# Dispatch of an expert layer: logits computed in the norm ahead, the table of tokens with its operands exchanged, more idle products

## The chip, the cores and the metric

The kernel runs on one core of one Trainium2 chip. The metric is the device time of the whole program in microseconds. The engines are named as in the profile: PE (TensorE's products; PEld its weight loads), DVE (VectorE), ACT (ScalarE), POOL (GpSimd), SP (the engine that issues the direct transfers). PE's granted clock has two levels in this trace, 1.00 (2.4 GHz) and 0.50 (1.2 GHz).

## The reference

4 x 1024 tokens of width 128 pass through four layers. Each layer is a modulated layer norm, a mixer (Mamba, head attention with a latent, linear attention, window attention), a second modulated norm and a feed-forward part. The feed-forward part of layer 0 mixes slots; those of layers 1, 2 and 3 are mixtures of experts with 16, 8 and 7 routed experts, two experts for each token. The routing of layer 1 is:

```
logits = xt @ Wg.T + bg
top_vals, top_idx = jax.lax.top_k(logits, TOPK)          # TOPK = 2
rw = jax.nn.softmax(top_vals.astype(jnp.float32), axis=-1)
out = jnp.einsum('teh,te->th', out_e, cw)                # cw: rw at the two chosen experts
```

Layer 2 routes without the bias. Layer 3 applies one more layer norm with weights of its own ahead of the routing, and an expert takes no more than a fixed number of tokens. All is float32.

## The kernel before

The activations stay on chip, features on partitions, tokens along the free dimension: `x_t` and `h_t` are 128 x 4096. Work goes by tiles of 512 tokens (`TILE`, `NT` = 8 of them) or of 128 (`KT` = 32). The program is a row of stages. A stage is an `nc.Block()` with one list of instructions per engine; the engines meet at its end, and within it wait for each other by semaphores. An engine works its list strictly in the written order.

**The norm** (`stage_norm`, L210 to L283). Per tile of 512: PE multiplies with the centering matrix (L239), ACT squares (L257), PE multiplies with the matrix of 1/128 (L244) to get the variance, ACT takes logarithm (L264) and exponential (L269), DVE multiplies (L278) and applies scale and shift (L281) into `h_t`. PE runs `center` two tiles ahead of `variance`. An f32 product shows as two MATMUL and two LDWEIGHTS records, a transpose as one.

**The dispatch** (`stage_dispatch`, L313 to L533) runs three times, as r1 (16 experts), r2 (8) and r3 (7). In its block:

- PE computes the logits: 32 products with 128 tokens of `h_t` stationary and the 16, 8 or 7 router columns moving (L382). Then it transposes `h_t` into rows of tokens, eight groups of four (L390); ACT copies each group out (L419) and SP stores it to memory (L374). Then come the counts: for each of the two choices a product with ones and one with an upper triangle (L395, L396). Then `E - 2` products whose result nobody reads (L400, "idle products" below). Last the table of tokens.
- DVE reads the logits (L465 or L467), finds the two best experts and their one-hot `hots` (L469 to L476), waits for the counts (L480), and works out the slot `dest` of each of the 64 x 128 (choice, token) pairs, split into `low` (0 to 127) and `high` (the block).
- The table of tokens, `token[slot in block, block]`, is a sum of 64 outer products: for each column g of pairs, `hot_low[:, g]` (128 pairs x 128 slots) and `hot_high[:, g]` (128 pairs x `NB` blocks, holding the token's number at its block). `NB` is 80, 72 and 21. `hot_low` is the stationary operand, `hot_high` the moving one (L410), and all 64 add up in one tile of PSUM. The operands come in eight chunks of eight in the order of `ORDER`: `hot_low` always from DVE (L512), `hot_high` from DVE (L518, four chunks), ACT (L426 and L431, three) or POOL (L440, one).
- DVE's list ends with the index and gates (L521 to L525), in r1 and r2 the expert of each block (L527 to L531), and then the copy of the table out of PSUM (L533). The next stage's gathers read it. SP asks for the next stage's weights after the eighth store (`prefetch`).

The norm ahead of r1 and r2 is called from `build` (`adaln(c, 1, ...)`, `adaln(c, 2, ...)`), the one ahead of r3 at the head of `stage_moe3` (L1120).

Of the kernel before, what the change touches and what calls it, by code (L numbers as in the profile page):

```python
# [209 lines left out]
def stage_norm(c, src, dst, scale, shift, sync=None, pool_=None):  # L210
# [5 lines left out]
    with ExitStack() as s:  # L216
# [5 lines left out]
        var_ps = s.enter_context(nc.psum_tensor(f"ln_var_ps{call}", [P, 4, TILE], F32))  # L222
# [5 lines left out]
        with nc.Block() as block:  # L228
# [6 lines left out]
            def _(pe):  # L235
# [6 lines left out]
                def variance(t):  # L242
                    pe.wait_ge(ln["sq"], base + t + 1)
                    nc.tensor.matmul(var_ps[:, t % 4, :], c.mean_w[:, :], sq[:, t % 2, :], start=True,  # L244
                                     stop=True).then_inc(ln["var"], 1)
                center(0)
                center(1)
                for t in range(NT):
                    variance(t)
                    if t + 2 < NT:  # L250
                        center(t + 2)

            @block.scalar
            def _(act):
# [7 lines left out]
                for t in range(NT):  # L262
                    act.wait_ge(ln["var"], base + t + 1)
                    nc.scalar.activation(lv[:, t % 4, :], var_ps[:, t % 4, :], ACT.Ln,  # L264
# [22 lines left out]
def adaln(c, layer, k_shift, k_scale, sync=None, pool_=None):  # L287
    stage_norm(c, c.x_t, c.h_t,
               lambda t: c.mod[:, layer, k_scale, bass.ds(t, 1)],
               lambda t: c.mod[:, layer, k_shift, bass.ds(t, 1)], sync, pool_)  # L290
# [22 lines left out]
def stage_dispatch(c, tag, experts, index, gates, token, prefetch, of_block=None, logits_bias=False, capacity=None,  # L313
# [11 lines left out]
    ORDER = (4, 0, 5, 1, 3, 6, 2, 7)  # L325
    both = [P, 2, KT, E]
    full = [P, KT, E]
    small = [P, KT]
    with ExitStack() as s:
# [6 lines left out]
        def sem(name):  # L336
            return s.enter_context(nc.semaphore(f"{tag}_{name}"))

        wr, slot = c.router_w[tag], c.slot_numbers
        number = c.numbers[:, 0, PAIRS:] if by_row else c.numbers[:, 0, 0:PAIRS]  # L340
# [13 lines left out]
        lg_ps, token_ps = psum("lg_ps", full), psum("token_ps", [P, TILE])  # L354
        pre_ps, tot_ps, tr_ps = psum("pre_ps", [P, 2, TILE]), psum("tot_ps", [P, 2, TILE]), psum("tr_ps", [P, 2, TILE])
        (logits, turned, rows_ready, rows_out, step, ex_ready, ex_done, hots_done, counted, dest_ready, low_done,
         high_pool, high_dve, high_act, away, token_done) = (sem(n) for n in (
             "logits", "turned", "rows_ready", "rows_out", "step", "ex_ready", "ex_done", "hots_done",
             "counted", "dest_ready", "low_done", "high_pool", "high_dve", "high_act", "away",
             "token_done"))  # L360
# [8 lines left out]
        with nc.Block() as block:  # L369
# [10 lines left out]
            def _(pe):  # L380
                for k in range(KT):
                    mm = nc.tensor.matmul(lg_ps[:, k, :], c.h_t[:, k * P:(k + 1) * P], wr[:, :],  # L382
                                          start=True, stop=True)
                mm.then_inc(logits, 1)
# [7 lines left out]
                for k in range(2):  # L392
# [3184 lines left out]
```

## Time and profile before

| | |
|---|---|
| median of three timed runs | 2416.64 us (2411.74 to 2428.04) |
| the profiled execution | 2403.21 us, span 2401.3 us, mean granted clock 0.885 |
| PE busy | 1935.0 us, 81% of the span |
| PEld busy | 1202.7 us, 50% |
| DVE busy | 1382.9 us, 58% |
| ACT busy | 901.6 us, 38% |
| POOL busy | 1026.5 us, 43% |

A busy share counts time with an instruction in the engine; a product at half the clock counts as busy for twice as long. The page's view of the span in 40 slices shows the granted clock and DMA beside the busy tenths. A query by stretches gives each engine's busy time, the clock and the share of DMA between two times; a timeline lists instructions merged in order of time, with the idle time ahead of each and what ended it. `(x128)` is a count of records.

### The profile page before, as it was taken

To read this page: it belongs to the slowest core of one execution; us is meant where nothing else is said; L and a number is where in the kernel's file an instruction comes from. 1 tells how busy PE (TensorE), PEld (TensorE's weight loads), DVE (VectorE), ACT (ScalarE), POOL (GpSimd) and SP (SyncE) were. 2 spreads that over 40 slices of the span, in tenths; PEclk is the share of its full clock that TensorE was granted. 3 is DMA by queue.
4 is the path that set the end of the run, shared out by engine and by line. 5 is a ranking of instruction groups with operands and counts; after the bars stand their busy time and mean duration, and the time that the engine had idled before them with its cause. 6 is when DMAs were issued, how large, how long until landed. Compare 5 with 4: busy or idle time off the path is not lost. (4 is left out here: it accounts for less than half of the span.)

```text
span 2401.3 us, 32563 instructions
## 1 busy us (share of the span) xinstructions
PE 1935.0 (81%) x11854; PEld 1202.7 (50%) x11921; DVE 1382.9 (58%) x1997; ACT 901.6 (38%) x1675; POOL 1026.5 (43%) x692
## 2 busy tenths in 40 slices
PE   4788888867699898878883598778856999868799
PEld 2333333322227666647562266578752566527554
DVE  0489898997653378867452366533224566634134
ACT  1656564534221322233231333535444344453221
POOL 0658586863000088831765433157773011101420
PEclk9999999999896689986996799769988899975899
DMA  5334343441100000002242100211143466403111
GB/s 175 124 120 153 123 150 124 141 148 44 72 1 1 4 1 1 1 1 89 75 86 65 31 1 2 105 30 51 49 98 82 114 164 164 111 22 140 29 60 62
DMA packets 99577, 180.71 MB, mean 75 GB/s; under 512 B 18316, under 2 KB 65307, under 8 KB 95226
## 3 DMA queue, kind: packets, MB, share of 16 engines
q1 hardware_dynamic: 88861, 157.58, 20.5%
q0 software_dynamic: 10560, 21.04, 3.7%
q8 instruction: 98, 1.61, 0.3%
q14 instruction: 58, 0.48, 0.1%
HBM read 139.88 MB, written 38.90 MB: 74 GB/s over the span
## 5 line engine op out<-in xcount | busy, mean ns | idle before, releaser
L3121 POOL TENSOR_TENSOR ma_dbu<-ma_dtu,ma_bsb 128x1024 f32<-128x1024 f32 x128 | 301.1, 2359 | 115.7 <-DVE ma_state L3159 115.7
L3159 DVE TENSOR_TENSOR_SCAN ma_state<-ma_da_ps,ma_dbu 128x1024 f32<-128x1024 f32 x128 | 292.2, 2283 | 66.1 <-ACT ma_da_ps L2968 65.7
L2836 PE MATMUL ma_y_ps<-ma_hc,ident 128*128 128x512 f32 x512 | 246.1, 603 | 1.1 <-DVE ma_hc L3168 1.1
L2968 ACT ACTIVATE ma_da_ps<-ma_dt,ma_a 128x512 f32<-128x512 f32 x256 | 169.5, 685 | 165.7 <-DVE ma_state L3159 165.5
L1432 POOL TENSOR_TENSOR h_pr<-h_q,h_kd 128x1408 f32<-128x1408 f32 x32 | 86.8, 2715 | 295.7 <-ACT h_vd L1523 295.0
L3168 DVE TENSOR_TENSOR ma_hc<-ma_state,ma_c_ps 128x1024 f32<-128x1024 f32 x128 | 156.1, 1220 | 16.7 <-PE ma_c_ps L2821 11.4
L2836 PEld LDWEIGHTS ma_y_ps<-ma_hc,ident 128*128 128x128 f32 x512 | 98.5, 192 | 84.5 <-issue 64.2
L2578 DVE TENSOR_REDUCE L3a_neg<-L3a_mx_ps 128x4 f32<-128x512 f32 x128 | 88.0, 688 | 91.0 <-PE L3a_mx_ps L2409 90.7
L2821 PE MATMUL ma_c_ps<-ma_bc,ma_pick 96*128 96x512 bf16 x256 | 78.8, 390 | 74.8 <-DVE ma_hc L3168 74.7
L2542 ACT ACTIVATE L3a_p<-L3a_st_ps 128x512 f32<-128x512 f32 x128 | 76.1, 596 | 138.9 <-PE L3a_st_ps L2435 138.6
L1470 PE MATMUL h_sc_ps<-h_pr,ident 128*128 128x256 f32 x512 | 120.8, 391 | 0.0
L440 POOL TENSOR_SCALAR r_hot_high<-slot_numbers,r_high,numbers 128x80 f32<-128x80 f32 (+2 forms) x24 | 34.0, 1435 | 181.4 <-DVE r_high L508 181.4
L1470 PEld LDWEIGHTS h_sc_ps<-h_pr,ident 128*128 128x128 f32 x512 | 100.1, 199 | 19.6 <-issue 6.4
L2821 PEld LDWEIGHTS ma_c_ps<-ma_bc,ma_pick 96*128 96x128 bf16 x256 | 19.3, 98 | 166.9 <-DVE ma_hc L3168 137.5
L944 POOL DMA_INDIRECT m_xs<-slots_sent,m_token x80 | 80.0, 1000 | 44.9 <-issue 23.2
L410 PE MATMUL r_token_ps<-r_hot_high,r_hot_low 128*128 128x80 f32 (+2 forms) x384 | 82.6, 408 | 16.8 <-DVE r_hot_high L518 16.8
L1438 POOL TENSOR_TENSOR h_pr<-h_e,h_vd 128x1280 f32<-128x1280 f32 x32 | 92.2, 2882 | 6.0 <-ACT h_e L1532 6.0
L410 PEld LDWEIGHTS r_token_ps<-r_hot_high,r_hot_low 128*128 128x128 f32 x384 | 82.1, 333 | 19.2 <-issue 19.2
L759 POOL DMA_INDIRECT m_xs<-slots_sent,m_from x72 | 71.4, 992 | 42.7 <-issue 21.6
L800 PE MATMUL m_h_ps<-m_xt,m_w1s 128*128 128x128 f32 x576 | 82.0, 289 | 6.9 <-issue 6.9
L615 PE MATMUL c_tr_ps<-ident,c_both 128*128 128x128 f32 x64 | 15.5, 388 | 87.0 <-DVE c_both L684 87.0
L768 POOL DMA_INDIRECT slots_back<-m_out,m_to x72 | 72.8, 1012 | 26.9 <-issue 20.9
(422 smaller groups left out, 4370.3 us busy)
## 6 DMA issues: line engine op xcount, KB each, us to landing
ma_bsb<-ma_b_rows SPq DMA_DIRECT2D x128, 512.0 KB, 3.6
m_w<-in_m_w SPq DMA_DIRECT2D x6, 2048.0 KB, 12.4
L3a_q<-L_q_parts SPq DMA_DIRECT2D x48, 192.0 KB
L3a_k<-L_k_parts SPq DMA_DIRECT2D x48, 192.0 KB
L_out<-L3a_o_sb SPq DMA_DIRECT2D x32, 256.0 KB, 3.6
slots_sent<-r_rows SPq DMA_DIRECT2D x24, 256.0 KB, 2.6
slots_back<-m_out SPq DMA_DIRECT2D x20, 256.0 KB, 2.3
spread<-zeros SPq DMA_DIRECT2D x4, 1024.0 KB, 10.5
```

The lines of the kernel that those rows point to most:

```text
L410: mm = nc.tensor.matmul(token_ps[:, 0:NB], hot_low[:, g, :], hot_high[:, g, :], start=(n == 0 and g == ch * CH), stop=(n == 7 and g == ch ...
L800: mm = nc.tensor.matmul(h_ps[:, n % 4, f * P:(f + 1) * P], w1s[:, n % 3, f * P:(f + 1) * P], xt[:, i % 2, u * P:(u + 1) * P], start=True, ...
L1432: return eng.tensor_tensor(pr1[:, n % 3, :, h0:h1, :], q.unsqueeze(3).to_broadcast(shape), kd[:, n % 4, :, :].unsqueeze(2).to_broadcast(sh ...
L1438: return eng.tensor_tensor(pr2[:, n % 2, h0:h1, :, :], e[:, n % 2, h0:h1, :].unsqueeze(2).to_broadcast(shape), v.unsqueeze(1).to_broadcast ...
L1470: mm = nc.tensor.matmul(sc_ps[:, n % 2, 0:HEADS * HEADS], c.ident[:, :], pr1[:, n % 3, d, :, :].rearrange("p h g -> p (h g)"), start=(d == 0),
L2578: nc.vector.tensor_reduce(neg[:, k // 4 % 2, :, k % 4:k % 4 + 1], mx_ps[:, k % 2, :].rearrange("p (h t) -> p h t", h=HG), AX.X, ALU.max, n ...
L2821: mm = nc.tensor.matmul(c_ps[:, t, :], pick[:, NS + j % NS, :], bc3[:, b % 2, part_of(t)], start=True, stop=True)
L2836: mm = nc.tensor.matmul(y_ps[:, t, :], c.ident[:, :], hc[:, n % 2, part_of(t)], start=False, stop=(j % NS == NS - 1))
L2968: mm = nc.scalar.activation(da_of(n)[:, t, :], dt[:, b % 2, h, part_of(t)], ACT.Exp, scale=a[:, j % NS, h:h + 1])
L3121: tt(dbu[:, n % 3, :], dtu[:, h, :], bsb[:, n % 4, :], ALU.mult).then_inc(S["dbu_ready"], 1)
L3159: nc.vector.tensor_tensor_scan(state[:, n % 2, :], da_of(n).rearrange("p t n -> p (t n)"), dbu[:, n % 3, :], 0.0, ALU.mult, ALU.add).then_ ...
L3168: tt(hc[:, n % 2, :], state[:, n % 2, :], c_ps[:, :, :].rearrange("p t n -> p (t n)"), ALU.mult).then_inc(S["hc_ready"], 1)
```

## The change

1. `stage_norm` takes a function `tensor_`. With it, PE runs `further(t)` for each tile: it waits until `h_t` of tile t is written and calls `tensor_(t)`. In the loop over tiles `further(t - 2)` stands behind `center(t + 2)`; the last two follow the loop. The variance gets three buffers of PSUM in place of four.
2. `stage_dispatch` takes the norm as an argument, and calls it with `logits_of`, which computes the four logit products of a tile. The dispatch block no longer computes logits. The norms ahead of r1, r2 and r3 are called this way.
3. The counts of the two choices stand behind the transposes of the fifth and eighth group (r1) or the third and sixth (r2, r3), not behind all eight.
4. `E + 2` idle products in place of `E - 2`.
5. The table: `hot_high` is stationary and `hot_low` moves, so PSUM holds `[block, slot]`. DVE copies it to SBUF, PE transposes it into `tr_ps`, and DVE copies it from there into `token`.

```diff
@@ stage_norm
+        VB = 3 if tensor_ else 4
...
+                def further(t):
+                    pe.wait_ge(ln["h"], base + t + 1)
+                    tensor_(t)
                 center(0)
                 center(1)
                 for t in range(NT):
                     variance(t)
                     if t + 2 < NT:
                         center(t + 2)
+                    if tensor_ and t >= 2:
+                        further(t - 2)
+                if tensor_:
+                    further(NT - 2)
+                    further(NT - 1)
@@ stage_dispatch
+    COUNT_AT = (4, 7) if E > 8 else (2, 5)
...
+        def logits_of(t):
+            for k in range(4 * t, 4 * t + 4):
+                mm = nc.tensor.matmul(lg_ps[:, k, :], c.h_t[:, k * P:(k + 1) * P], wr[:, :], start=True, stop=True)
+            if t == NT - 1:
+                mm.then_inc(logits, 1)
+        norm(logits_of)
...
-                for k in range(KT):
-                    mm = nc.tensor.matmul(lg_ps[:, k, :], c.h_t[:, k * P:(k + 1) * P], wr[:, :],
-                                          start=True, stop=True)
-                mm.then_inc(logits, 1)
+                def count(k):
+                    pe.wait_ge(hots_done, k + 1)
+                    flat = hots[:, k, :, :].rearrange("p k e -> p (k e)")
+                    nc.tensor.matmul(tot_ps[:, k, 0:KT * E], ones[:, :], flat, start=True, stop=True)
+                    nc.tensor.matmul(pre_ps[:, k, 0:KT * E], upper[:, :], flat, start=True,
+                                     stop=True).then_inc(counted, 1)
                 for q in range(NT):
...
                     mm.then_inc(turned, 1)
-                for k in range(2):
...
+                    if q in COUNT_AT:
+                        count(COUNT_AT.index(q))
                 pe.wait_ge(rows_ready, NT)
-                for k in range(E - 2):
+                for k in range(E + 2):
                     nc.tensor.matmul(tr_ps[:, k % 2, :], c.mean_w[:, :], c.h_t[:, 0:TILE], start=True, stop=True)
...
-                        mm = nc.tensor.matmul(token_ps[:, 0:NB], hot_low[:, g, :], hot_high[:, g, :],
+                        mm = nc.tensor.matmul(token_ps[0:NB, 0:P], hot_high[:, g, :], hot_low[:, g, :],
...
                 mm.then_inc(token_done, 1)
+                pe.wait_ge(table_ready, 1)
+                nc.tensor.transpose(tr_ps[:, 0, 0:NB], table[0:NB, :], c.ident[0:NB, 0:NB]).then_inc(table_turned, 1)
...
                 dve.wait_ge(token_done, 1)
-                done(nc.vector.tensor_copy(token[:, :], token_ps[:, 0:NB]))
+                nc.vector.tensor_copy(table[0:NB, :], token_ps[0:NB, 0:P]).then_inc(table_ready, 1)
+                dve.wait_ge(table_turned, 1)
+                done(nc.vector.tensor_copy(token[:, :], tr_ps[:, 0, 0:NB]))
```

## Rows read from the trace of the kernel before

**Rows 1.** The page, 40 slices of the span (60 us each), granted clock in tenths.

```profile
PEclk9999999999896689986996799769988899975899
```

**Rows 2.** Stretches of r1, then tables of r2 and r3, by engine.

```profile
core 0: us, PE busy (x) PEld busy (x) DVE busy (x) ACT busy (x) POOL busy (x), PEclk, DMA share, GB/s
1059.00:1071.00 12.00, 12.00 (x29) 4.89 (x27) 6.69 (x11) 11.41 (x20) 0.00 (x0) 1.00 0.00 1
1074.80:1087.70 12.90, 12.90 (x64) 12.90 (x65) 1.00 (x3) 1.23 (x1) 0.00 (x0) 0.53 0.00 1
1087.70:1092.50 4.80, 4.80 (x23) 4.08 (x24) 4.29 (x7) 2.40 (x5) 0.00 (x0) 0.50 0.44 124
1092.70:1096.70 4.00, 1.94 (x12) 1.07 (x11) 3.83 (x7) 2.09 (x4) 0.00 (x0) 1.00 1.03 287
1097.20:1109.30 12.10, 12.10 (x29) 5.08 (x27) 11.54 (x13) 0.00 (x0) 0.00 (x0) 1.00 0.72 276
1109.40:1114.40 5.00, 0.00 (x0) 0.01 (x1) 4.86 (x16) 3.05 (x11) 3.15 (x4) 0.87 0.00 0
1114.40:1142.00 27.60, 27.57 (x128) 27.37 (x128) 17.59 (x39) 11.71 (x38) 8.67 (x5) 0.50 0.00 1
1555.40:1582.80 27.40, 27.40 (x128) 27.27 (x128) 15.91 (x39) 11.32 (x38) 8.50 (x5) 0.50 0.06 26
2190.10:2217.40 27.30, 27.30 (x128) 27.27 (x128) 13.42 (x35) 9.39 (x37) 7.38 (x5) 0.50 0.27 116
```

**Rows 3.** Who waited for the tile of logits: us, times.

```profile
  DVE r_lg L467: 24.9, 2
  DVE r_lg L465: 11.9, 1
```

**Rows 4.** Timeline of r1, table: start, us, engine, line, what, idle time before.

```profile
1114.42 27.57 PE L410 MATMUL r_token_ps<-r_hot_high,r_hot_low 128*128 128x80 f32 x128 [5.09 <-DVE r_hot_high L518]
...
1125.84 1.94 DVE L518 TENSOR_SCALAR r_hot_high<-slot_numbers,r_high,numbers 128x80 f32<-128x80 f32 x8
...
1132.03 0.20 DVE L531 CAST m_of_block<-r_owner 128x80 int32<-128x80 f32 x1
...
1142.09 0.24 DVE L533 CAST m_token<-r_token_ps 128x80 uint32<-128x80 f32 x1 [9.86 <-PE r_token_ps L410]
```

**Rows 5.** Timeline of r2 and r3, end of the table.

```profile
1566.68 1.90 DVE L518 TENSOR_SCALAR r_hot_high<-slot_numbers,r_high,numbers 128x72 f32<-128x72 f32 x8
...
1582.98 0.23 DVE L533 COPY m_token<-r_token_ps 128x72 f32<-128x72 f32 x1 [11.43 <-PE r_token_ps L410]
...
2201.01 1.69 DVE L518 TENSOR_SCALAR r_hot_high<-slot_numbers,r_high,numbers 128x21 f32<-128x21 f32 x8
...
2217.59 0.18 DVE L533 COPY m_token<-r_token_ps 128x21 f32<-128x21 f32 x1 [13.97 <-PE r_token_ps L410]
```

**Rows 6.** Timeline of linear attention, loads of 128 columns at full clock.

```profile
1420.15 0.97 PEld L1842 LDWEIGHTS a_pj<-mean_w,a_sq 128*128 128x128 f32 x8 [2.00 <-DVE a_q L2044]
```

**Rows 7.** Timeline of r1's norm: its last tiles and what follows.

```profile
1067.43 1.02 PE L244 MATMUL ln_var_ps<-ln_sq,mean_w 128*128 128x512 f32 x2
...
1069.15 1.98 PE L244 MATMUL ln_var_ps<-ln_sq,mean_w 128*128 128x512 f32 x4
...
1073.70 0.55 DVE L281 TENSOR_SCALAR h_t<-ln_xn,mod 128x512 f32<-128x512 f32 x1
...
1088.00 0.69 DVE L465 TENSOR_TENSOR r_lg<-r_lg_ps,router_b 128x512 f32<-128x512 f32 x1 [11.91 <-PE r_lg_ps L382]
```

**Rows 8.** Timeline of r3, DVE at the counts.

```profile
2179.72 0.62 DVE L480 COPY r_tot<-r_tot_ps 128x448 f32<-128x448 f32 x1 [1.87 <-PE r_pre_ps L396]
```

**Rows 9.** Timeline of head attention, a lone product between DVE and ScalarE.

```profile
1050.27 0.29 DVE L1623 TENSOR_TENSOR h_on<-h_sum_ps,h_rden 128x128 f32<-128x128 f32 x1
...
1050.62 0.47 PE L1480 MATMUL h_y_ps<-ident,h_on 128*128 128x128 f32 x1 [3.48 <-DVE h_on L1623]
...
1051.13 0.59 ACT L1538 COPY h_y<-h_y_ps 128x512 f32<-128x512 f32 x1 [6.62 <-PE h_y_ps L1480]
```

More of the change, by code:

```diff
@@ L207, in _, with stage_norm @@
                 dve.wait_ge(step, 11 + LAYERS)
-def stage_norm(c, src, dst, scale, shift, sync=None, pool_=None):
+def stage_norm(c, src, dst, scale, shift, sync=None, pool_=None, tensor_=None):
     nc, base, call = c.nc, c.ln_calls * NT, c.ln_calls
@@ L243, in variance @@
                     pe.wait_ge(ln["sq"], base + t + 1)
-                    nc.tensor.matmul(var_ps[:, t % 4, :], c.mean_w[:, :], sq[:, t % 2, :], start=True,
+                    nc.tensor.matmul(var_ps[:, t % VB, :], c.mean_w[:, :], sq[:, t % 2, :], start=True,
                                      stop=True).then_inc(ln["var"], 1)
+                def further(t):
+                    pe.wait_ge(ln["h"], base + t + 1)
+                    tensor_(t)
                 center(0)
@@ L310, with stage_dispatch @@
 LIMIT, ALPHA = 7.0, 1.702
-def stage_dispatch(c, tag, experts, index, gates, token, prefetch, of_block=None, logits_bias=False, capacity=None,
+def stage_dispatch(c, tag, norm, experts, index, gates, token, prefetch, of_block=None, logits_bias=False, capacity=None,
                    per=None, by_row=False):
@@ L339, in stage_dispatch @@
         wr, slot = c.router_w[tag], c.slot_numbers
+        lg_ps, logits = psum("lg_ps", full), sem("logits")
+        def logits_of(t):
[4 more added lines that the diff above has]
+        norm(logits_of)
         number = c.numbers[:, 0, PAIRS:] if by_row else c.numbers[:, 0, 0:PAIRS]
@@ L353, in stage_dispatch @@
         rows = sb("rows", [P, KT, P])
-        lg_ps, token_ps = psum("lg_ps", full), psum("token_ps", [P, TILE])
+        table, token_ps = sb("table", [P, P]), psum("token_ps", [P, TILE])
         pre_ps, tot_ps, tr_ps = psum("pre_ps", [P, 2, TILE]), psum("tot_ps", [P, 2, TILE]), psum("tr_ps", [P, 2, TILE])
-        (logits, turned, rows_ready, rows_out, step, ex_ready, ex_done, hots_done, counted, dest_ready, low_done,
-         high_pool, high_dve, high_act, away, token_done) = (sem(n) for n in (
-             "logits", "turned", "rows_ready", "rows_out", "step", "ex_ready", "ex_done", "hots_done",
+        (turned, rows_ready, rows_out, step, ex_ready, ex_done, hots_done, counted, dest_ready, low_done,
+         high_pool, high_dve, high_act, away, token_done, table_ready, table_turned) = (sem(n) for n in (
+             "turned", "rows_ready", "rows_out", "step", "ex_ready", "ex_done", "hots_done",
              "counted", "dest_ready", "low_done", "high_pool", "high_dve", "high_act", "away",
-             "token_done"))
+             "token_done", "table_ready", "table_turned"))
         if not capacity:
@@ L1131, in stage_moe3, with norm @@
         loaded = sem("loaded")
+        def norm(logits_of):
+            stage_norm(c, c.h_t, c.h_t, lambda t: vec(c, "ln_g"), lambda t: vec(c, "ln_b"), tensor_=logits_of)
         def prefetch(sp):
@@ L1135, in prefetch @@
                 sp.dma_start(dst[:, :, :, :], ins[name]).then_inc(loaded, 16)
-        stage_dispatch(c, "r3", E, index, gates, token, prefetch, capacity=capacity, per=PER, by_row=True)
+        stage_dispatch(c, "r3", norm, E, index, gates, token, prefetch, capacity=capacity, per=PER, by_row=True)
         with ExitStack() as s2, nc.Block() as block:
```

20 lines of the change are left out of this document (6 added, 14 removed).

## The prediction

> **What bounds the kernel around the change.** I began with the clock line of the page [rows 1]: the granted clock of TensorE (PE) dips at the dispatches of the three expert layers (r1 about 1075 to 1142 us, r2 1525 to 1583, r3 2159 to 2218). The page's chain of waits covers only the last stretch of the program, so I went on with busy time and clock by stretch [rows 2]. Read down r1: the norm runs at 1.00 with PE busy all the time; the logits (L382) at 0.53, 12.9 us; the transposes (L390) start at 0.50 and are at 1.00 from 1092.7; the idle products (L400) run at 1.00; then PE does nothing for 5.0 us, and the table of tokens (L410) takes 27.6 us at 0.50, the lower level of 1.2 GHz, from its first to its last product. r2 and r3 do the same at 27.4 and 27.3 us.
>
> Then who waits. VectorE (DVE) waits for the logits 11.9 us in r1 and 24.9 us in r2 and r3 together, 36.8 in all [rows 3]. At the end DVE has all else done and waits for the table 9.86, 11.43 and 13.97 us, 35.3 in all [rows 4, 5]. Nothing of another engine covers either: the stage ends with DVE's copy L533, and the gathers of the next stage need what it writes. So at most 72 us lie here, two waits for PE in each dispatch, both at 1.2 GHz.
>
> **Part 1, logits inside the norm.** Removed: the 36.8 us. Added: 32 products in each norm, 64 passes (an f32 product shows as two records). Price of a pass with a 128-column stationary and few moving columns at the full clock: 8 of them in 0.97 us, 0.121 us each [rows 6]; at 1.2 GHz it is 12.9 / 64 = 0.20 us [rows 2]. In the norm the full clock holds and PE is the bound: 4 passes of 512 a tile, 1067.43 to 1069.15, is 1.72 us, with no idle time [rows 2, 7]. So what is added stands on the path. I take 0.121: a tile's four products cost 0.97 us. Five tiles' worth (0 to 4) come ahead of the last variance: 4.85 us later. From there to the last h tile ScalarE and DVE now go unhindered, some 0.4 us less than the 4.2 us of before (1070.01, half-way in the row of four, to 1074.25) [rows 7]: +4.5. The logits of the last tile follow it alone: 0.97 and a wake-up of 0.15: +5.6 us a norm, 16.9 in three. DVE's two or three settings ahead of L465 end 1.1 us into the stage in r1, and were always outside the 11.9. At the half-speed price, 0.20, the norm would grow by about 9.5 us; at half of the 1.2 GHz price, 0.10, by 4.6.
>
> The three var buffers instead of four cost nothing: the wait for sq of a tile already implies that ScalarE has read the variance three tiles back. That the norm now runs inside the stage function moves no DMA.
>
> **Part 2, counts between the transposes.** In r1 and r2 DVE's own chain already sets when the counts can start, so nothing is won. In r3 DVE waited 1.87 us for them behind the last transposes [rows 8]; the count now comes after the sixth tile: -0.9 us. The price is PE standing at a count while two tiles' transposes are queued behind it, and ScalarE's row copies, SP's stores and the weight loads behind those. All of them start several us earlier with the logits gone, and the weights are asked for over 20 us before they are used. Zero; if that cover went, 1 to 2 us in r2 and r3.
>
> **Part 3, four more idle products.** 4 x 2 x 0.43 = 3.4 us (12.1 us for 28 records at 1.00 [rows 2]). The 5.0 us in which PE was idle shrink to 1.6 in r1, about 1 to 2 in r2 and r3. The products end before the first operands of the table, so they cost zero on the path. If the clock is low when they start, they overrun by 2 to 3 us in r2 and r3; since the table is then ahead of its operands anyway, 1 to 2 us of that reach the end.
>
> **Part 4, the table turned round.** Still 64 products, 128 passes; the stationary is now 80, 72 or 21 columns and 128 columns move. Before, a pass took 27.57 / 128 = 0.215 us whether 80 or 21 columns moved [rows 2, 4]: the load of 128 columns set it. At 1.2 GHz 128 moving f32 columns take as long, so the exchange alone buys nothing. It pays only if the clock is up. What the trace has nearest: the f32 transposes of L390, also 128 moving columns, back to back, brought the clock from 0.50 to 1.00 with nothing else on PE [rows 2]; the table with 80 moving never left 0.50 in 27.6 us. And PE now comes to the table from 1.00 with a short pause. I take the full clock, 0.121 us a pass (bounds 0.107, half of 0.215, and 0.215).
>
> The Trainium skill says otherwise on both counts. Its page "TensorE: Matmul & The Clock Gate", section "Why this matters for your kernels", says that keeping TensorE busy without a break gets it to the full clock; the table was busy without a break for 27.6 us and stayed at 0.50, so the trace doesn't agree. The same page of the Trainium skill, section "Part 4: PE-mode transpose", says that transposes don't count as busy for the clock; in this trace it rose during them. By the first rule the exchange of operands would change nothing for an engine that is busy already, which is rival A.
>
> At 0.121 the table needs 15.5 us, and its operands now set the pace: eight chunks, the first ready at about 1114.3, the last when DVE's last L518 ends, 1127.78, 1568.58, 2202.70 [rows 4, 5]. PE comes to the last chunk up to 1.3 us late and needs 1.94 for it, so it ends about 3 us after these: 1131.1, 1571.7, 2205.5 (times of before, not shifted). DVE is done with its own work at 1132.23, 1571.55, 2203.62. So in r1 it no longer waits, in r2 0.3, in r3 2.0. Won: 35.3 - 2.3 = 33.0. Added: a copy of the table, 0.24 as L533 in r1, and the turn on PE; the nearest is a lone product between two engines, from DVE's end 1050.56 to the next copy at 1051.13, 0.57 us [rows 9]. 0.8 us each, 2.4: net -30.6. At 0.107 it is 1.4 better; at 0.215 nothing is won and the 2.4 are lost.
>
> **Sum.** 36.8 - 16.9 + 0.9 + 30.6 = 51.4 us. The profiled execution had a span of 2401.3 and 2403.2 us in all, so it would be near 2352. It lies 13.4 us below the median of the three timed runs, 2416.6 (2411.7 to 2428.0). The saving is in stages that repeat alike, so I take it off the median: 2366 us.
>
> Downstream I expect nothing: the gathers of the next stages start when the table is there, and their pace is POOL's; the weights have landed by then. The clock levels change at other places of later stages when all moves by tens of us; such differences are a few us of either sign, as the spread of the runs shows.
>
> **Rivals.**
> A. The clock stays at 1.2 GHz in the table. What was busy before is busy after, at the same level. For: three tables at 0.50 throughout, with 80, 72 and 21 moving columns alike. Against: the transposes, and that PE reaches the table from 1.00. Then 36.8 - 16.9 + 0.9 - 2.4 = 18.4 saved: 2398 us. Chance 0.06. The Trainium skill's rule quoted above points this way.
> B. Only part is won: the logits in the norm at nearer 0.20 than 0.12 (12 us lost over three norms), or the clock is low when products and table start in r2 and r3 and comes late (3 to 8 us lost). For: r2 and r3 enter the stage after a pause, and their logits stretch fell to half clock. 30 to 42 saved: 2375 to 2387. Chance 0.11.
> C. Slower: the mixed stream in the norm doesn't hold the full clock. Passes with few moving columns ran at about 0.5 for 12.9 us after a norm [rows 2]. If the level falls in the tile loop, a tile costs 2 x (1.72 + 0.86) = 5.2 us in place of 1.72: some 22 us a norm against 12.3 won. It decides from the point where all three norms fall and the table, reached at low clock, stays there too: 3 x (22 - 12.3 + 0.8) = +31, 2448 us. With only the norms low and the table at full clock, 2 us faster remain. Against: two thirds of each tile's time in the loop is still the 512-column passes, and the logits only join after six of those in a row. Chance 0.03.
> Forecast: 0.80.
>
> **Range and chances.** About 1% (24 us) is what a measurement of this kernel can tell from no change. The forecast's own range is 2353 to 2376 (bounds of the pass price, spread of the runs). Taking in most of B gives 2350 to 2388. Faster by over 1%: forecast and B, 0.90. Within 1%: A and the mild form of C, 0.07. Slower: 0.03.
>
> **What would show it.** L410's records in 16 to 18 us with gaps in front of L518's and L431's operands, clock near 1.00; the idle time ahead of DVE's table copy 0 to 2 us; the norm's tile pitch 2.6 us at clock 1.00, and its stage 5 to 6 us longer; no DVE wait for lg_ps; the pause ahead of the table under 2 us. The prediction is wrong if L410 stays at 0.50, if the norm's clock falls, or if the next stages wait for weights.

## The result, and the profile after

| | before | after |
|---|---|---|
| median beside each other, four runs each | 2414.19 us (2403.05 to 2428.04) | 2346.26 us (2336.39 to 2352.1) |
| ratio, 95% interval | | 0.9712 [0.965, 0.9773] |
| profiled execution, span | 2403.2, 2401.3 | 2352.1, 2350.2 |
| mean granted clock | 0.885 | 0.905 |
| PE busy | 1935.0 | 1911.1 |
| PEld busy | 1202.7 | 1155.1 |

Faster, and outside the forecast's range: 2346 us lies 4 us below its lower end and 20 below the forecast. The two profiled spans differ by 51.1 us; the sum of the prediction was 51.4.

The first view is the page's clock line of after, 40 slices of 58.8 us. Counted from 0, slices 18, 26 and 36 lie at r1, r2 and r3, though not over quite the same instructions as before: they show 8, 8 and 8 where [rows 1] had 6, 6 and 5.

```profile
PEclk9999999999797589988997699889988899978899
```

Stretches of after, with the columns of [rows 2]: the body of r1's norm, its last logits, the first transposes, the idle products, and the three tables.

```profile
1060.00:1078.00 18.00, 18.00 (x76) 10.71 (x74) 8.37 (x14) 12.80 (x22) 0.00 (x0) 0.95 0.00 0
1078.30:1082.00 3.70, 3.18 (x16) 2.96 (x16) 1.24 (x2) 0.44 (x1) 0.00 (x0) 0.60 0.00 0
1082.40:1087.70 5.30, 4.26 (x20) 3.44 (x20) 4.87 (x9) 4.08 (x6) 0.00 (x0) 0.67 0.51 140
1093.00:1110.00 17.00, 17.00 (x37) 7.19 (x35) 16.27 (x27) 2.83 (x10) 2.93 (x3) 0.91 0.51 194
1110.24:1126.20 15.96, 14.81 (x128) 13.94 (x128) 15.79 (x37) 11.69 (x38) 8.65 (x5) 1.00 0.00 1
1534.88:1550.80 15.92, 14.91 (x128) 13.87 (x128) 15.71 (x38) 11.42 (x38) 8.58 (x5) 1.00 0.16 66
2150.34:2165.10 14.76, 14.46 (x128) 12.61 (x128) 13.50 (x35) 9.47 (x37) 7.45 (x5) 1.00 0.59 253
```

In the last three rows the clock is 1.00 where it was 0.50, and PE's busy time is shorter than the stretch in r1 and r2: it waits for operands. DVE is busy for nearly all of it. The 128 passes take 16.0, 15.9 and 14.8 us, against 27.6, 27.6 and 27.5 from the first to the last of them; the stretches of [rows 2] are a little shorter than that in r2 and r3.

The timeline of r1 in after, from the norm's last logits to the end (start, us, engine, line, what, idle time before). L355 is the logits, L477 DVE's first setting, L485 its read of the logits, L428 the table, L553 its copy, L432 the turn, L555 the second copy.

```profile
1071.08 0.96 PE L355 MATMUL r_lg_ps<-router_w,h_t 128*128 128x16 f32 x8
1073.69 0.96 PE L355 MATMUL r_lg_ps<-router_w,h_t 128*128 128x16 f32 x8
...
1078.35 1.29 PE L355 MATMUL r_lg_ps<-router_w,h_t 128*128 128x16 f32 x8 [0.20 <-DVE h_t L291]
1080.10 1.89 PE L355 MATMUL r_lg_ps<-router_w,h_t 128*128 128x16 f32 x8 [0.46 <-DVE h_t L291]
...
1082.56 0.90 DVE L477 MEMSET r_seg<- 128x1008 f32 x1 [2.51 <-PEq L230]
...
1083.67 0.69 DVE L485 TENSOR_TENSOR r_lg<-r_lg_ps,router_b 128x512 f32<-128x512 f32 x1
...
1110.24 6.07 PE L428 MATMUL r_token_ps<-r_hot_low,r_hot_high 128*80 128x128 f32 x48
...
1117.23 8.99 PE L428 MATMUL r_token_ps<-r_hot_low,r_hot_high 128*80 128x128 f32 x80 [0.92 <-ACT r_hot_high L451]
...
1121.66 1.93 DVE L538 TENSOR_SCALAR r_hot_high<-slot_numbers,r_high,numbers 128x80 f32<-128x80 f32 x8
...
1128.08 0.29 DVE L553 COPY r_table<-r_token_ps 80x128 f32<-80x128 f32 x1
1128.42 0.29 PE L432 MATMUL r_tr_ps<-ident,r_table 80*128 80x80 f32 x1 [2.21 <-DVE r_table L553]
1128.75 0.24 DVE L555 CAST m_token<-r_tr_ps 128x80 uint32<-128x80 f32 x1 [0.38 <-PE r_tr_ps L432]
```

The pitch of a tile is 1073.69 - 1071.08 = 2.61 us. L485 has no idle time ahead, where [rows 7] showed 11.91. Part of that wait has moved: DVE stands 2.51 us at the end of the norm's block, until PE has done the last logits and the block ends (L477). The same setting waited 0.78 us in before; over the three places it is 6.5 us against 2.1. L553 has none either, where [rows 4] showed 9.86: DVE itself is last in r1, and PE had stood 2.21 us when the table to turn was there. The last two tiles' logits show 1.29 and 1.89 us in place of 0.96; over that stretch the mean clock is 0.60. The 0.95 of the norm's body has the same reason at its other end: the clock is 0.50 until 1062 us, and the stretch from 1069 to 1078 us reads 1.00.

In r3 a wait of 1.25 us is left, where [rows 5] showed 13.97. The view of who waits for whom (us in all, times, the longest) has three rows in which DVE waits for a product of PE in the dispatches, and none for the logits any more [rows 3]:

```profile
DVE r_tot L500 <- PE r_pre_ps L405: 1.9, 3, 0.8
DVE r_table L553 <- PE r_token_ps L428: 1.2, 1, 1.2
DVE m_token L555 <- PE r_tr_ps L432: 1.1, 3, 0.4
```

Its middle row is this one of r3's timeline; the turn costs 0.33 to 0.38 us of waiting in each place.

```profile
2165.19 0.28 DVE L553 COPY r_table<-r_token_ps 21x128 f32<-21x128 f32 x1 [1.25 <-PE r_token_ps L428]
```

### The profile page after: what moved, and what is told of

Read it like the earlier page. It is cut to its first block and busy times, and to the rows that moved or that the text cites. A ratio compares the mean times of both kernels' runs of the same rounds, so it can differ in the third digit from the quotient of the medians.

```text
span 2350.2 us, 32687 instructions
## 1 busy us (share of the span) xinstructions
PE 1911.1 (81%) x11948; PEld 1155.1 (49%) x11948; DVE 1386.4 (59%) x2000; ACT 902.9 (38%) x1675; POOL 1024.9 (44%) x692
## 5 line engine op out<-in xcount | busy, mean ns | idle before, releaser
L1494 PEld LDWEIGHTS h_sc_ps<-h_pr,ident 128*128 128x128 f32 x512 | 100.1, 199 | 19.8 <-issue 5.4
L790 POOL DMA_INDIRECT slots_back<-m_out,m_to x72 | 72.9, 1012 | 27.5 <-issue 20.9
L2331 POOL TENSOR_TENSOR L3a_r<-L3a_f,L3a_pt 128x512 f32<-128x512 f32 x16 | 18.4, 1155 | 144.3 <-ACT L3a_pt L2521 144.3
L624 POOL DMA_INDIRECT c_got<-slots_back,index x64 | 60.6, 948 | 46.1 <-POOLq L307 26.9
```

Source lines behind the costliest of these rows:

```text
L1494: mm = nc.tensor.matmul(sc_ps[:, n % 2, 0:HEADS * HEADS], c.ident[:, :], pr1[:, n % 3, d, :, :].rearrange("p h g -> p (h g)"), start=(d == 0),
```

## How the runs are compared

The spread of the kernel before is 33 us, so small parts are read from the traces. In each profile I cut three pieces per place: the **norm** (from its first setting to the last tile of `h_t`), **to read** (from there to DVE's first read of the logits), and **read to end** (from there to the end of the last copy into `token`). "Three places" is their sum over r1, r2 and r3, "rest" the span without it. Times in us, worked out from the starts and durations in each trace.

| kernel | norm r1/r2/r3 | to read | read to end | three places | rest |
|---|---|---|---|---|---|
| before | 18.6/19.2/19.9 | 13.8/13.1/14.4 | 54.3/46.0/45.1 | 244.4 | 2156.9 |
| e1_before | 20.2/19.8/18.9 | 14.4/14.4/14.4 | 54.3/46.8/45.1 | 248.3 | 2159.1 |
| after | 24.1/23.3/24.0 | 3.6/2.2/3.1 | 45.3/35.4/31.5 | 192.5 | 2157.7 |
| e2_after | 24.1/23.2/24.0 | 3.6/2.2/3.1 | 45.3/34.9/31.4 | 191.9 | 2158.2 |
| g2_after | 24.1/23.8/24.0 | 3.6/3.1/3.1 | 45.4/35.0/31.5 | 193.4 | 2159.3 |
| e3_table_only | 20.2/18.6/18.9 | 14.4/13.7/14.4 | 45.2/35.8/34.7 | 215.9 | 2165.8 |
| e4_logits_only | 22.5/23.8/23.8 | 3.0/3.1/3.1 | 54.7/45.7/43.9 | 223.6 | 2166.5 |
| e5_old_products | 24.1/23.5/22.8 | 3.6/2.2/3.1 | 45.3/36.0/32.5 | 193.1 | 2170.2 |
| e6_old_table | 24.2/23.3/23.7 | 3.6/2.2/3.1 | 44.6/44.8/40.7 | 210.2 | 2153.2 |
| e7_products_only | 18.5/18.9/17.4 | 13.8/13.4/13.8 | 53.0/46.8/43.7 | 239.3 | 2145.2 |
| e8_no_products | 19.1/19.4/18.9 | 13.3/13.0/14.4 | 45.1/35.8/34.7 | 213.6 | 2160.0 |
| f2_short_list | 24.1/24.2/24.0 | 2.3/2.3/2.8 | 44.8/34.8/32.5 | 191.7 | 2152.3 |
| f3_logits_twice | 28.6/28.2/28.1 | 8.3/5.0/5.1 | 45.2/35.4/31.5 | 215.4 | 2154.3 |
| f4_counts_last | 22.5/23.4/23.8 | 3.0/2.2/3.1 | 45.6/35.1/31.9 | 190.6 | 2169.4 |
| f1_before_hold | 18.5/18.7/19.9 | 13.8/13.6/14.4 | 54.3/46.7/45.0 | 245.0 | 2145.7 |
| g3_before_hold | 20.2/20.2/20.0 | 14.4/14.4/14.4 | 54.3/46.8/45.1 | 250.0 | 2153.8 |
| g1_after_hold | 22.5/23.7/22.8 | 3.0/3.1/2.2 | 45.2/34.9/32.1 | 189.5 | 2153.1 |

Over the unaltered kernels and their `hold` forms, "three places" repeats within 6 us and the sum of "read to end" within 1. "Rest", which only the three `hold` kernels and f2 touch, ranges over 25 us.

What moves the norm is the clock at its start. In r1 it is at 0.50 when the norm begins, in every profile; how long it stays there differs between executions of one kernel. The first profile of before, then e1_before:

```profile
1055.69:1058.47 2.78, 2.78 (x4) 1.13 (x5) 0.06 (x1) 1.82 (x2) 0.00 (x0) 0.50 0.02 6
1058.47:1061.70 3.23, 3.23 (x9) 1.50 (x8) 0.00 (x0) 2.22 (x4) 0.00 (x0) 1.00 0.01 3
1056.71:1062.76 6.05, 6.05 (x7) 2.42 (x8) 0.06 (x1) 2.99 (x4) 0.00 (x0) 0.50 0.00 1
```

With the old norm, 2.8 us at 0.50 go with a norm of 18.5 or 18.6 us (before, e7, f1), 3.8 us with 19.1 (e8) and 6.0 to 6.2 us with 20.2 (e1, e3, g3). With the logits in it, 2.8 us go with 22.5 (e4, f4, g1) and 6.0 to 6.2 with 24.1 or 24.2 (after, e2, g2, e5, e6, f2). So with starts alike the logits lengthen the norm of r1 by 3.9 us, and 1.6 us of any difference in it can be luck of the execution.

## Experiments on the change's parts

**e1_before, e2_after**: both kernels once more, unaltered.

> The kernel before, unchanged. Two theories of why the medians moved by 68 us where the profiled executions moved by 51. Theory S (spread): executions of one and the same kernel differ by up to 25 us, in stages that the change doesn't touch, and the true gain is near 51: this run lies within 0.5% of the other runs of the kernel before, some of them near 2403 us, some over 2420, and its profile differs from the first profile by 5 to 20 us outside the norms and dispatches. Theory E (elsewhere): the first profile of before was a lucky one by its norms and dispatches, the true gain is 65 to 70: norm plus dispatch of r1, r2, r3 (87.2, 78.9, 80.0 us in the first profile) come out 10 to 15 us longer in this profile.

> The changed kernel, unchanged. Theory S: ratio 0.975 to 0.980 to the kernel before (48 to 60 us), and norm plus dispatch near 73.7, 61.5 and 59.4 us again, 51 less than before in sum. Theory E: ratio 0.969 to 0.973 (65 to 75 us), and stages outside the norms and dispatches are together 10 us or more shorter than in the kernel before.

e1: 2408.33 us (12 runs), ratio 1.0002 [0.997, 1.0033]. e2: 2346.07 us (6 runs), ratio 0.9749 [0.9705, 0.9794]. The saving repeats, somewhat smaller; the median of three on which the forecast stood does not. Neither theory fits whole. The ratio lies between the two; the three places of e1 are 3.9 us longer than in the first profile, where E wanted 10 to 15, and its rest is 2.2 us longer, where S wanted 5 to 20.

**e3_table_only**: the kernel before, with only the operands exchanged and the turn.

```diff
-  mm = nc.tensor.matmul(token_ps[:, 0:NB], hot_low[:, g, :], hot_high[:, g, :],
+  mm = nc.tensor.matmul(token_ps[0:NB, 0:P], hot_high[:, g, :], hot_low[:, g, :],
```

> The kernel before with the operands of the table exchanged and the table turned once more; logits, counts and the number of idle products as before. Theory C (it is the clock, and the exchange alone lifts it): PE comes to the table after 5 to 6 us of pause, at 0.50, rises within the first chunks, and the table takes 17 to 20 us in place of 27.5; DVE's wait for it falls from 35.3 to under 8 us in three; 26 to 30 us faster (ratio 0.988). Rival P (the short pause is needed): the table stays at 0.50 and takes 27.5 us; 2 to 3 us slower.

2383.9 us (4 runs), ratio 0.9897 [0.984, 0.9954]. Read to end falls from a mean of 145.8 (before, e1) to 115.7: 30.1 us for the exchange alone. The table's rows, r1 to r3:

```profile
1117.60:1133.60 16.00, 15.89 (x128) 15.45 (x128) 15.83 (x37) 11.72 (x38) 8.69 (x6) 0.90 0.00 1
1547.70:1563.60 15.90, 15.88 (x128) 15.37 (x128) 15.69 (x38) 11.39 (x38) 8.56 (x5) 0.90 0.08 32
2180.70:2197.20 16.50, 16.48 (x128) 14.12 (x128) 13.52 (x35) 9.48 (x37) 7.45 (x5) 0.85 0.46 195
```

It starts at 0.50 after the old pause of 5 to 6 us, and the clock rises while it runs: the mean is 0.85 to 0.90. So theory C holds, and the tables are a little shorter than its 17 to 20 us. The exchange itself brings the clock up; whether it needs the idle products ahead of it is for e8 to say. The exchange alters two things at once, fewer columns stationary and more of them moving, and no run parts them.

**e8_no_products**: e3 with the idle products of L400 left out altogether (`range(0)`).

> The kernel before with the operands of the table exchanged and turned once more, and no idle product at all: PE is idle some 17 us ahead of the table and surely comes to it at 0.50. Theory C: the level rises within the first two chunks also from here, since 128 columns move without a pause; table 18 to 21 us, DVE's wait for it 2 to 6 us each; 20 to 28 us faster than the kernel before. Rival P: the table stays at 0.50, 27.5 us: 3 us slower than before.

2368.29 us (4 runs), ratio 0.9843 [0.978, 0.9905]. PE stands idle for 17 us ahead of r1's table and the table still takes 16 (timeline, then the stretch):

```profile
1112.86 15.98 PE L410 MATMUL r_token_ps<-r_hot_low,r_hot_high 128*80 128x128 f32 x128 [17.05 <-DVE r_hot_high L520]
```

```profile
1112.90:1128.90 16.00, 15.90 (x128) 15.41 (x128) 15.83 (x37) 11.66 (x38) 8.61 (x5) 0.90 0.00 1
```

The tables of r2 and r3 also start at 0.50 and take 16.7 and 16.5 us. Read to end is 115.6, that of e3: with the exchanged table the products of the kernel before buy nothing. e8's timed median even lies below e3's, with so few runs that I draw nothing from it.

**e6_old_table**: after, with `hot_low` stationary again. **e7_products_only**: before, with `E + 2` idle products. Both let the old table start at full clock.

> The changed kernel, but the table as before: hot_low stationary (128 columns), hot_high moving (80, 72, 21), not turned once more. PE arrives from 1.00 with the short pause. Theory R (roles decide): the level falls to 0.50 within the table in r2 and r3 at least, tables take 20 to 27 us, 20 to 30 us slower than the changed kernel; r1 with 80 columns moving may hold 1.00. Rival P (only the pause matters): all three tables at 1.00 in 15 to 17 us, and 2 to 3 us faster than the changed kernel, for want of the extra copy and turn.

> The kernel before with E + 2 idle products in place of E - 2 and nothing else. Theory R: the table with 80, 72 and 21 columns moving falls to 0.50 whatever the pause: within 0.5% of before; if r1 with its 80 columns holds the full clock, 8 to 12 us faster by that alone. Rival P: 25 to 33 us faster.

e6: 2365.12 us (4 runs), ratio 0.9848 [0.9788, 0.9907]. e7: 2394.9 us (10 runs), ratio 0.9949 [0.9912, 0.9986]. The old tables of e6 by stretch:

```profile
1105.95:1122.08 16.13, 15.09 (x128) 14.58 (x128) 15.96 (x37) 11.69 (x38) 8.64 (x5) 1.00 0.01 1
1534.06:1560.20 26.14, 26.14 (x128) 25.94 (x128) 16.00 (x39) 11.41 (x38) 8.59 (x5) 0.53 0.09 38
2153.31:2177.89 24.58, 24.38 (x128) 24.18 (x128) 13.50 (x35) 9.48 (x37) 7.46 (x5) 0.57 0.39 167
```

All three began at 1.00. With 80 columns moving it kept the clock this once; with 72 and 21 it fell to 0.50 after 1.6 and 3.6 us. That is theory R, at 18 us slower than after in place of 20 to 30, in the three places and in the medians alike. In e7 the tables began at 1.00 too, and the one with 80 columns fell as well (mean 0.54 over the table):

```profile
1109.70:1135.90 26.20, 26.11 (x128) 25.77 (x128) 17.54 (x39) 11.67 (x38) 8.62 (x5) 0.54 0.00 1
```

So arriving at 1.00 is not enough for the old roles, and arriving at 0.50 costs the new ones little (16.7 us in place of 15.9 in r2, 16.5 in place of 14.8 in r3, nothing in r1). What e7 wins in its three places, 7 us against the mean of the two profiles of before, is 3.5 in the norm, 1.2 in to read and 2.3 in read to end. Only the last can come of its edit; norm and to read lie ahead of the idle products, and there it is the execution. Why its timed median lies 12.9 us below before stays open.

**e5_old_products**: after, with `E - 2` idle products.

> The changed kernel with E - 2 idle products in place of E + 2, so PE stands idle 3.4 us longer ahead of each table. Theory C (the clock falls in the pause, and the table then starts low): PE comes to the table at 0.50 in all three, is back at 1.00 within 3 to 7 us, and being ahead of its operands for most of the table loses 1 to 3 us a dispatch: 3 to 8 us slower than the changed kernel. Rival P (the short pause is what keeps the table at the full clock): all three tables stay at 0.50, 12 us longer each: 30 us slower than the changed kernel, about 2378.

2349.32 us (5 runs), ratio 0.9765 [0.9708, 0.9822]. Tables 16.0, 16.6 and 15.8 us; r1 and r2 start at 0.50, r3 at 1.00 and falls 0.5 us later, all are back at 1.00 within 3 to 5 us of their start. Rival P falls. Read to end is 113.8 against 112.2 in after: the four products are worth 1.6 us in this one profile, 0.6 in r2 and 1.0 in r3.

**e4_logits_only**: after, with the old table, the counts last and `E - 2` products.

> Only the logits in the norm; table, counts and idle products as before. By my sum 36.8 - 16.9 = 20 us faster (ratio 0.992), norms 5.6 us longer each, clock in the norms' loops 1.00, no wait of DVE for the logits. Rival (the gain is hidden or given back): the rest of the dispatch takes longer because its transposes and counts start at the lower clock; under 12 us faster.

2386.0 us (10 runs), ratio 0.9909 [0.9882, 0.9937]. Norm and to read are 79.3, against 100.6 in the mean of before and e1: 21.3 us won. All three tables take 27.5 us at 0.50; this is the one of r1:

```profile
1107.16:1134.73 27.57, 27.57 (x128) 27.35 (x128) 17.58 (x39) 11.70 (x38) 8.65 (x5) 0.50 0.00 1
```

Read to end in r3 is 1.2 us shorter even with the counts last; DVE's wait for them is 0.77 us there, where [rows 8] showed 1.87.

**f3_logits_twice**: after, each logit product issued twice, to price a pass.

> The changed kernel with each logit product in the norm issued twice (same result). It measures the price of the passes that were added to the norm. Theory (TensorE is the bound in the norm, 0.121 us a pass at the full clock, of 32 products nearly all on the path): each norm 6 to 8 us longer, norm and dispatch of the three together 211 to 216 us in place of 192, the pitch of a tile 3.6 us in place of 2.6. If the denser stream of short passes brought the clock down, a tile would take 5 us or more and each norm some 20 us longer. If the passes filled gaps, the sum would stay under 200.

One run, 2371.68 us. The three places grow by 22.9 us (192.5 to 215.4), by 7.6 us a norm with what follows it; the table part is the same to 0.1. In the body of the norm the pitch becomes 3.51 us (timeline, then a stretch):

```profile
1066.34 1.85 PE L356 MATMUL r_lg_ps<-router_w,h_t 128*128 128x16 f32 x16
1069.85 1.85 PE L356 MATMUL r_lg_ps<-router_w,h_t 128*128 128x16 f32 x16
```

```profile
1069.00:1077.00 8.00, 8.00 (x46) 5.61 (x44) 2.47 (x4) 4.29 (x7) 0.00 (x0) 1.00 0.00 0
```

(3.51 - 2.61) / 8 = 0.112 us a pass, all of it on the path, and the clock holds at 1.00 in the loop even with twice the short passes. Over the three places it is 22.9 / 192 = 0.119 us a pass. That includes r1's end, where the clock fell 2 us ahead of the last tile: the logits left over ran at 0.50, and to read took 8.3 us, against 5.0 and 5.1 in r2 and r3.

**f4_counts_last**: after, `count(0)` and `count(1)` behind all transposes.

> The changed kernel with both choices' counts behind all eight groups of transposes, as in the kernel before. Theory (the counts' place matters only in r3): norm and dispatch of the three together 0.5 to 2 us longer than 192, nearly all of it in r3, r1 and r2 within 0.5 us. Rival (their place between the transposes holds back rows, stores and weight loads): a gain from putting them last, 1 us or more in one of the dispatches or in the stage after it.

One run, 2361.93 us. Read to end is 112.6 against 112.2: 0.4 us more in r3 (31.9), 0.3 more in r1 and 0.3 less in r2. The three places are 1.9 us shorter, nearly all from r1's norm (22.5 in place of 24.1), which the counts come after; that is the short start at 0.50 again. Neither theory's total fits. In r3 DVE waits 0.77 us for the counts here and 0.36 in after: 0.4 us for their place, in one profile. It is no more than the execution can give: in g1, whose dispatch is that of after, the same wait is 1.01 us and r3 takes 32.1.

**f2_short_list**: after, with DVE's first settings on GpSimd, `E` idle products, the copy of the table ahead of two steps of DVE's tail, and the idle products of the next section in window attention. Of its edit only two settings and the number of products are shown.

```diff
-                nc.vector.memset(seg[:, :, 1:], 1.0)
-                done(nc.vector.memset(seg[:, :, 0:1], 0.0))
+                nc.gpsimd.memset(seg[:, :, 1:], 1.0).then_inc(set_, 1)
+                nc.gpsimd.memset(seg[:, :, 0:1], 0.0).then_inc(set_, 1)
...
-                for k in range(E + 2):
+                for k in range(E):
```

> The changed kernel with E idle products in place of E + 2, the three settings at the head of VectorE's list given to GpSimd, the copy of the table ahead of the last two steps of the block's owner, and the eight bf16 products of the run before this one in window attention. Theory (after the change VectorE's own list sets the end of each dispatch, and no wait for TensorE is left): norm and dispatch together fall from 192 us in the three places to 188 to 190 (1.05, 0.65 and 0.6 us of settings, some 0.4 us of the tail in r1), the tables still at 14.7 to 17 us and full clock; the time is 2338 to 2346 with the part in window attention. Rival (TensorE or the weight loads are the bound there): 192 us as before.

2345.98 us (5 runs), ratio 0.9754 [0.9732, 0.9775]. A miss: 191.7 us in the three places. To read is 1.3 us shorter in r1 and 0.3 in r3, read to end 0.5 and 0.6 shorter in r1 and r2; but r3's table starts 2.49 us after the products, its mean clock is 0.89, and 1.0 us is lost again. The rest of the miss is in the norms, 1.1 us longer than in after, which the edit leaves alone. Shortening DVE's list wins where DVE is last (r1); in r3 PE was still last, and DVE waited 2.30 us for the table in place of 1.25.

## Experiments on the rest of the time

The three places account for 55 us, the timed medians for 63 to 68 (67.9 in the first comparison, 63.2 beside e2, 65.2 beside g2). In window attention, DVE's first to last read of the scores' maxima took 226.3 us in the first profile of before, 235.6 in e1_before and 239.6 in f4. The longer ones have low clock behind a short pause: none in the first profile of before past the stage's start, 6.8 and 17.1 us in e1_before, 41 us in f4. From e1_before's timeline, and two of its stretches:

```profile
2063.62 0.61 PE L2403 MATMUL L3a_mx_ps<-L3a_masks,ident_bf 128*128 128x512 bf16 x1 [2.68 <-DMA L3a_k<-L_k_parts]
```

```profile
2050.00:2060.00 10.00, 9.43 (x224) 6.08 (x226) 7.25 (x18) 4.07 (x7) 0.00 (x0) 1.00 0.62 146
2064.00:2080.00 16.00, 14.86 (x204) 8.69 (x206) 7.69 (x18) 3.15 (x6) 0.00 (x0) 0.50 0.35 85
```

PE waits 2.68 us for a group's keys, then runs at 0.50 for 17 us: 204 products in 16 us, where it had done 224 in 10. A wait of this kind can also leave the clock alone: 1.67 us in e4 was followed by no fall. Of the thirteen profiles without the products below, nine have such a stretch of low clock, and four (before, e6, e7, f3) have none.

**f1_before_hold, g3_before_hold, g1_after_hold**: eight bf16 products of 512 columns ahead of that wait, in three of the sixteen groups, on before (twice) and after. **g2_after** is after, unaltered, beside g1 and g3. The edit also puts the wait for `mx_done` ahead of the products; PE has to pass both waits either way.

```diff
+                    if k >= 2:
+                        pe.wait_ge(mx_done, k - 1)
+                    if m == 0 and g in (6, 14, 15):
+                        for _ in range(8):
+                            nc.tensor.matmul(mx_ps[:, k % 2, :], c.ident_bf[:, :], masks[:, 1, :], start=True, stop=True)
                     if m == 0:
                         pe.wait_ge(loaded[u], LOADS * (g // BUFS_QK + 1))
-                    if k >= 2:
-                        pe.wait_ge(mx_done, k - 1)
```

> The kernel before, unchanged in its dispatch; in window attention, ahead of the first `maximum` of groups 6, 14 and 15, TensorE runs eight bf16 products of 512 columns (0.21 us each at the full clock) that nobody reads, before it waits for the group's keys. Theory (the spread of the times, and so the miss of the forecast's base, sits largely in those three pauses): the low clock that followed them (up to 44 us of the core's span in some profiles, none in others) is gone, the core takes 223 to 229 us (226 to 242 in ten profiles so far), the median lies 4 to 10 us under that of the kernel before, and the runs lie closer together than 30 us. Rival (the spread comes from many places): the median within 3 us of the kernel before or 1 to 3 us above it (5 us of products, part of them outside the pauses), the spread as wide as before.

> The changed kernel with nothing else than the eight bf16 products ahead of groups 6, 14 and 15 in window attention. Theory (the change wins 54 us in the three norms and dispatches and nothing elsewhere; what the timed medians show beyond it, 60 to 68 us, is the low clock after pauses in window attention, which happens to fall on the kernel before more often): 52 to 58 us under the kernel before with the same products, run beside it; median 2342 to 2348. Rival (the change also makes later stages faster): 60 us or more also between the two with the products.

> The changed kernel, unaltered, on the same chip as the other two. Theory: 0 to 4 us above the one with the products in window attention; ratio to the kernel before 0.974 to 0.978. Rival (no part of window attention in it): the same time as with the products, and the same distance of 60 us or more to both forms of the kernel before.

> The kernel before with the eight bf16 products in window attention, once more, beside the changed kernel with them. Theory: 3 to 6 us under the kernel before (ratio 0.9975 to 0.999), 52 to 58 us above the changed kernel with them. Rival: no difference to the kernel before.

| | median, runs | ratio to before |
|---|---|---|
| f1_before_hold | 2401.56 (12) | 0.9985 [0.9965, 1.0006] |
| before, beside g1 to g3 | 2412.64 (17) | |
| g3_before_hold | 2403.4 (12) | 0.997 [0.9952, 0.9987] |
| g2_after | 2347.47 (5) | 0.975 [0.9722, 0.9777] |
| g1_after_hold | 2346.85 (5) | 0.9753 [0.9726, 0.9781] |

In all four profiles with these products (f2 is the fourth) PE has no idle time at the three places, and the clock drops nowhere in window attention but at its start. The runs lie closer together: within 17.3 us in f1 and 7.5 in g3, against 22.8 and 23.5 for before beside them. The stretches of g3 at the place shown for e1:

```profile
2050.00:2060.00 10.00, 10.00 (x216) 6.04 (x212) 6.55 (x14) 4.14 (x7) 0.00 (x0) 1.00 0.57 147
2064.00:2080.00 16.00, 16.00 (x327) 9.37 (x325) 10.36 (x23) 5.49 (x10) 0.00 (x0) 1.00 0.47 125
```

With the pauses filled, before and after are 2403.4 - 2346.85 = 56.6 us apart; without, 65.2. The products take 9.2 us off before (4.7 in f1, whose interval includes 1) and 0.6 off after. The theory of g1 and g3 said 52 to 58 with the products; the 9.2 is more than its 3 to 6. By these medians 5 to 9 us of the measured difference would be before's low clock in window attention, and the change itself worth some 55. That is likely and not shown: the intervals of g1 and g2 are 6.6 us wide to each side, so 56.6 and 65.2 can't be told apart by them, and only g3's 9.2 (3.1 to 11.6) is clear of zero.

The profiles don't show that the dips cost the kernel before more. DVE's stretch takes 226.3 and 235.6 us in before and 228.1, 228.0 and 234.5 in after (g2's profile has a dip of 20.5 us), and the rest outside the three places is 2156.9 and 2159.1 against 2157.7, 2158.2 and 2159.3. All three profiled executions of after, 2352.1, 2351.95 and 2354.6 us, lie 6 to 7 us above the median of their runs. What the faster ones did otherwise has no trace.

## Why the prediction was wrong, point by point

- **Bound, and the two waits for PE**: right. The waits ahead of L485 and L553 are gone but for 1.25 us in r3, and e3 and e4 win each by itself. What is left of the first, the last tile's logits, stands ahead of L477, and the forecast had counted it in the 5.6 us. "The norm runs at 1.00" [rows 2] was read from a stretch that begins 3.3 us into the norm; the norm starts at 0.50.
- **Part 1, price of a pass** (0.121 taken): 0.112 measured by f3 at 1.00 in the loop, 0.119 over all. Pitch forecast 2.6, measured 2.61. Norm and to read together, three places: 100.6 in the mean of before and e1, 80.3 in after and e2, 20.3 us won; 21.1 with f1 and g3, g2 and g1 taken in. Forecast 36.8 - 16.9 = 19.9. Right. The last two tiles at 0.60 were not foreseen; they cost 1.3 us of PE's time in r1 (1.29 + 1.89 - 2 x 0.96), of which 0.6 reaches DVE's read (to read 3.6 us against 3.0 in e4, f4 and g1).
- **Part 2, counts**: -0.9 forecast for their place; 0.4 by f4, no more than the spread. The wait of 1.87 us [rows 8] went mostly with the logits: it is 0.77 in e4, with the counts last, and 0.36 in after. "In r1 and r2 nothing" held.
- **Part 3, idle products at zero**: nearly right. e5 puts four of them at 1.6 us of gain in r2 and r3. The pause that was to be 1.6 us in r1 is 0.11, as the products themselves began at 0.50 (mean 0.91) and overran; the table starts 26.6 us after DVE's read of the logits with four products more and without them (e5) alike. The forecast's idea that PE's high clock on arrival helps decide the table's level failed: e8 and e3 rise from 0.50, e6 and e7 fall from 1.00.
- **Part 4, exchange** (-30.6): 30.1 by e3. The exchange alone buys nothing at the lower clock, as the forecast says: in e8 the first 24 passes of r2's table take 5.09 us at 0.50, 0.212 each, against 0.215 with the old roles. But the exchange is also what brought the clock up. The argument that pointed there was the one by the transposes [rows 2]; that it is the columns in motion that count is an analogy, since no run varies them alone. "DVE waits 0, 0.3 and 2.0" came out as 0, 0 and 1.25.
- **Downstream nothing, a few us of either sign**: nothing of the change was found there. The noise is not a few us: rest ranges over 25.
- **Sum and base**: here it failed, at the step "the saving is in stages that repeat alike, so I take it off the median". The forecast lies 19.7 us above the result.
  - The base was a median of three, 2416.6. All 86 runs of before have a median of 2407.9 (2394.9 to 2428.1), so it was 8.7 us high; a fifth of single runs reach it.
  - The stages do not repeat alike. The three places take 244.4 to 250.0 us in four profiles of before, with or without `hold`, and the one that priced the saving is the shortest. The means are 246.9 before and 191.8 after, a saving of 55.1 us and not 51.4. Of the 3.7 us, 2.5 are that one profile and 1.2 that after came out below the 193.0 it was to have.
  - 2407.9 - 55.1 = 2352.8, near the three profiled executions of after, but the 15 runs of after have a median of 2347.0 (2336.4 to 2360.4). These last 6 us stay open; the dips in window attention are the likely place and not shown to be.
  - A slip of 0.8: 2416.6 - 51.4 is 2365.2, and the forecast says 2366.

  The profiled execution, 2403.2, gave 2352, which the prediction had written down. That it was the nearer base is luck: it too is a single execution, 4.7 us below the median. The range held the error of the edit's prices and not that of the base, and 2350 left no room for it.
- **Rivals**: A (table stays at 0.50) fell by e3. Its table is what e4 has, with the old roles: 18.4 us saved by the rival's sum, 23.3 by e4's median. The rule of the Trainium skill quoted there (page "TensorE: Matmul & The Clock Gate", section "Why this matters for your kernels"), that an engine kept busy gets the full clock, isn't borne out: the old table is busy without a break for 27.5 us at 0.50 in e4, and falls from 1.00 in e6. B and C fell: from the first logits to the last tile or two the three norms of after run at 1.00, and so does the loop in f3.

No kernel here beats after by more than the runs can tell; f2 and g1 equal it.

## What to carry to other kernels

Where PE does many small f32 products, let the operand with more columns move and the one with fewer stand, even at the price of a turn of the result; here it was 30 us for one line and a transpose. Put short products that others wait for into a loop whose engine runs at full clock. Give the range of a forecast the spread of its base as well as the error of its prices. Taking the mean of all executions seen, profiled ones too, is not enough by itself: here it was four, with a mean of 2414.9, still 7 us high. Look in two traces of the same kernel, where there are two, whether the stage that a saving is priced in repeats; when it does not, look for the clock at its start and behind short waits first.

## What was not expected of the hardware

- The same 128 passes, PE busy without a break, run at 0.50 with 128 columns stationary and 72 or 21 moving, and fall to it if they start at 1.00 (26.1 and 24.6 us, e6). With the roles exchanged they rise to 1.00, also if they start at 0.50 after 17 us of idling (16.0 us, mean 0.90, PE busy 15.9 us, e8). With 80 moving both were seen (16.1 us in e6, 26.2 in e7).
- Over the 12 runs of e1_before, the time goes with the mean granted clock (correlation -0.90): the spread of one and the same program goes mostly with TensorE's clock. What sets the clock differently from run to run was not found.
- In window attention a wait of 1.2 to 2.7 us in an otherwise busy stretch was followed by nothing (1.67 us in e4) or went with 7 to 44 us at 0.50 (44 in e5, with a wait of 2.17). With 1.9 us of idle products in its place, the clock did not fall in any of four profiles.
- A norm of one and the same kernel starts at 0.50 and stays there for 2.8 us in one execution and 6.0 in another, and is 1.6 us longer for it.
